# Local attention in 64x64 products over 128 keys, and the layer norm's scale in an eviction

**Profile.** One profiled execution on the slowest core, in us unless ns is written; L12 is line 12 of the kernel. 1 busy time (PEld: TensorE's weight loads), 2 busy tenths in 40 slices (PEclk: granted clock), 3 DMA queues, 4 the chain that ended last, 5 costly groups with the idle time before them and its releaser, 6 DMA issues. The chain is left out here.

```text
span 2133.3 us, 34371 instructions
## 1 busy us (share of the span) xinstructions
PE 1825.5 (86%) x9900; PEld 714.9 (34%) x9900; DVE 908.9 (43%) x1101; ACT 1302.0 (61%) x1542; POOL 508.2 (24%) x1063
## 2 busy tenths in 40 slices
PE   6899999999999996377778777389999999967997
PEld 3311111111111111155566566233333333343333
DVE  5206411010101102667767675446666667743322
ACT  4799999999999995255555455244444444411221
POOL 2333333333333332010000000133333343300000
PEclk9999999999999998578888887689999999987999
DMA  6660351000000001300000000700000000001111
GB/s 171 107 156 12 42 67 19 0 0 0 0 0 0 0 0 25 100 1 1 1 0 0 0 0 1 194 29 0 0 0 0 0 0 0 0 30 45 51 49 35
DMA packets 48307, 60.58 MB, mean 28 GB/s; under 512 B 10144, under 2 KB 41482, under 8 KB 47202
## 3 DMA queue, kind: packets, MB, share of 16 engines
q1 hardware_dynamic: 48258, 60.02, 12.1%
HBM read 51.77 MB, written 6.67 MB: 27 GB/s over the span
## 5 line engine op out<-in xcount | busy, mean ns | idle before, releaser
L400 ACT ACTIVATE a_probs<-a_psS 128x1536 f32<-128x1536 f32 x544 | 735.4, 1459 | 19.8 <-PE a_psS L639 18.5
L647 PE MATMUL a_acc<-a_probs,a_VS 128*32 128x512 f32 x3264 | 435.3, 605 | 0.0
L639 PE MATMUL a_psS<-a_QT,a_KT 64*128 64x512 bf16 x1638 | 327.1, 384 | 30.9 <-ACT a_probs L400 27.5
L1801 DVE TENSOR_TENSOR c_ring<-c_ring 128x1024 f32<-128x1024 f32 x160 | 235.3, 1502 | 114.2 <-ACT c_ring L1688 114.2
L516 DVE COPY a_accS<-a_acc 128x512 f32<-128x512 f32 x8 | 5.5, 691 | 641.2 <-PE a_acc L647 641.2
L1688 ACT ACTIVATE c_ring<-c_psS 128x1024 f32<-128x1024 f32 x176 | 179.7, 1021 | 91.6 <-PE c_psS L1906 54.0
L639 PEld LDWEIGHTS a_psS<-a_QT,a_KT 64*128 64x128 bf16 x1638 | 60.3, 93 | 435.6 <-ACT a_probs L400 190.8
L326 POOL COPY a_VS<-a_V 128x36 f32 x408 | 88.9, 218 | 437.6 <-PE a_acc L647 437.6
L1900 PE MATMUL c_psS<-c_QP,c_KT 64*128 64x512 f32 x712 | 189.9, 632 | 0.4 <-issue 0.4
L1945 PE MATMUL c_acc<-c_ring,c_VS 128*64 128x512 f32 x704 | 172.2, 606 | 2.2 <-ACT c_ring L1688 2.2
L322 POOL COPY a_KT<-a_K 128x256 bf16 x408 | 152.9, 400 | 61.0 <-PE a_psS L639 57.8
(11 more groups left out here) (339 smaller groups left out, 2333.2 us busy)
## 6 DMA issues: line engine op xcount, KB each, us to landing
a_K<-a_k_parts SPq DMA_DIRECT2D x36, 208.0 KB
a_K<-in_full_mask SPq DMA_DIRECT2D x4, 1664.0 KB, 13.6
c_mask<-in_full_mask SPq DMA_DIRECT2D x1, 6656.0 KB, 29.6
d_w<-in_d_w SPq DMA_DIRECT2D x24, 256.0 KB, 3.3
a_k_parts<-a_K SPq DMA_DIRECT2D x11, 384.0 KB
d_wb<-d_wscratch SPq DMA_DIRECT2D x8, 512.0 KB, 5.0
a_K<-a_tail SPq DMA_DIRECT2D x6, 416.0 KB
c_ctxT<-in_ctxT SPq DMA_DIRECT2D x1, 2496.0 KB, 14.6
```

The costliest lines, as they stand in the source:

```text
L400: act.activation(probs[:, k, :], psS[k % 2][:, :], ACT.Exp).then_inc(exps, 1)
L639: last = pe.matmul(psS[k % 2][:, r * HALF:(r + 1) * HALF], KT[rows, c, j // 2, :], QT[rows, half, j // 2, :], start=True, stop=True)
L647: last = pe.matmul(acc[SLOT * j:SLOT * (j + 1), half, :], VS[:, c, SLOT * j:SLOT * (j + 1)], probs[:, b // 3, b % 3 * HALF:(b % 3 + 1) * H ...
L1801: dve.tensor_tensor(dsum[:, :, cols], dsum[:, :, cols], probs[:, s, :, cols], ALU.add).then_inc(summed, 1)
```

**Old kernel.**

| what | value |
|---|---|
| time, median of 3 runs | 2139.96 us (2136.7 to 2142.51) |
| the profiled execution | 2135.01 us, span 2133.3 us |
| busy shares of the span | PE 86%, DVE 43%, ACT 61%, POOL 24% |
| local transformer, 1000 to 1050 us: busy | PE 36.84, DVE 37.08, ACT 27.15, POOL 5.26 us of 50 |
| granted TensorE clock there | 0.86 of full speed |

**Computes.**

```python
def local_attention(q, k, v):              # b, h, n, d = 1, 8, 1024, 64
    w = n // WINDOW                        # WINDOW = 64
    bq = q.reshape(b, h, w, WINDOW, d) * QK_SCALE
    ...
    bk, bv = (look_around(bk), look_around(bv))   # the window before and the own one
    ...
    sim = jnp.einsum('bhwid,bhwjd->bhwij', bq, bk)
    mask = (i < j) | (i > j + WINDOW) | (j == -1)
    sim = jnp.where(mask, -jnp.finfo(sim.dtype).max, sim)
    attn = jax.nn.softmax(sim, axis=-1)
    out = jnp.einsum('bhwij,bhwjd->bhwid', attn, bv)

def _layer(x, wqkv, qs, ksc, wo, lg, lb, w1, b1, w2, b2):
    h = shift_token(x)
    q, k, v = jnp.split(h @ wqkv, 3, axis=-1)
    ...
    q, k = rotary_xpos(l2norm(q) * qs, l2norm(k) * ksc)
    o = local_attention(q, k, v)
    x = x + o @ wo
    h = shift_token(x)
    h = (h - mu) / jnp.sqrt(var + 1e-05) * lg + lb
    a, g = jnp.split(h @ w1 + b1, 2, axis=-1)
    x = x + (a * jax.nn.gelu(g, approximate=False)) @ w2 + b2
```

**Modification.** Each window of 64 queries now meets only its 128 keys, in products of 64x64 blocks of the array with 128 columns; K is kept twice so that each window's keys lie side by side. Scores, band, exponentials and transposed probabilities are half as large, and come in one group instead of two, ahead of the projection. For the product with V, DMA makes a second copy of V, shifted by 64 tokens, in SBUF. The sums' eviction of o is cut in two. The layer norm's lg and lb are loaded one to a partition, and applied where h is evicted from its transpose.

```diff
+                    sp.dma_start(vs[0:WINDOW, c, :], v[WINDOW:P, (c - 1) % VRING, :]).then_inc(vs_ready[c], 16)
+                    sp.dma_start(vs[WINDOW:P, c, :], v[0:WINDOW, c, :]).then_inc(vs_ready[c], 16)
...
                 if on is not None:
-                    act.wait_ge(eT_done, on * 2 + 1)
-                    act.activation(eT[:, 0:LHEADS, :], psE[:, :].rearrange("p (c k) -> p c k", k=P), ACT.Copy).then_inc(eT_ready, 1)
+                    act.wait_ge(eT_done, on + 1)
+                    act.activation(eT[:, :, :], psE[:, :].rearrange("p (c k) -> p c k", k=P), ACT.Copy).then_inc(eT_ready, 1)
...
-                if on is not None:
-                    act.wait_ge(eT_done, on * 2 + 2)
-                    act.activation(eT[:, LHEADS:2 * LHEADS, :], psE[:, :].rearrange("p (c k) -> p c k", k=P), ACT.Copy).then_inc(eT_ready, 1)
...
-                    for j in range(2):
-                        f = slice(j * LHD, j * LHD + LHD)
-                        act.activation(qT[f, :, j, :], psQ[f, 0:INNER].rearrange("p (c k) -> p c k", k=P), ACT.Copy).then_inc(qkT_ready, 1)
...
+                    act.activation(qT[:, :, :], psQ[:, 0:INNER].rearrange("p (c k) -> p c k", k=P), ACT.Copy).then_inc(qkT_ready, 1)
+                    act.activation(kT[:, c % 2, :, WINDOW:WINDOW + P], keys, ACT.Copy).then_inc(qkT_ready, 1)
+                    act.activation(kT[:, (c + 1) % 2, :, 0:WINDOW], keys[:, :, WINDOW:P], ACT.Copy).then_inc(qkT_ready, 1)
...
-                    doa(dve.tensor_tensor(sims[:, (c - 1) % 2, 0:LPAIRS, :], psS[:, :, :], tb, ALU.add))
+                    doa(dve.tensor_tensor(sims[:, (c - 1) % 2, :, :], psS[:, :, :], tb, ALU.add))
                     dve.sem_inc(banded, 1)
-                if an is not None:
-                    doa(dve.reduce_max(smx[:, (c - 1) % 2, 0, 0:LPAIRS], sims[:, (c - 1) % 2, 0:LPAIRS, :], AX))
+                    doa(dve.reduce_max(smx[:, (c - 1) % 2, 0, :], sims[:, (c - 1) % 2, :, :], AX))
+                    doa(dve.tensor_scalar(smx[:, (c - 1) % 2, 1, :], smx[:, (c - 1) % 2, 0, :], -1.0, None, ALU.mult))
+                    dve.sem_inc(max_ready, 1)
...
-                if an is not None:
-                    dve.wait_ge(sims_done, an * 2 + 2)
-                    doa(dve.tensor_tensor(sims[:, (c - 1) % 2, LPAIRS:LHEADS, :], psS[:, :, :], tb, ALU.add))
-                    dve.sem_inc(banded, 1)
...
-                if an is not None:
-                    doa(dve.reduce_max(smx[:, (c - 1) % 2, 0, LPAIRS:LHEADS], sims[:, (c - 1) % 2, LPAIRS:LHEADS, :], AX))
...
-                    dof(dve.tensor_tensor(h[:, :], h[:, :], flat(lg[:, bass.ds(fn // TILES, 1), :]), ALU.mult))
-                    dof(dve.tensor_tensor(h[:, :], h[:, :], flat(lb[:, bass.ds(fn // TILES, 1), :]), ALU.add))
...
-                    dof(dve.tensor_copy(h2T[:, :], psX[:, 0:P]))
+                    dof(dve.tensor_scalar(h2T[:, :], psX[:, 0:P], lgT[:, bass.ds(fn // TILES, 1)], lbT[:, bass.ds(fn // TILES, 1)],
+                                          ALU.mult, ALU.add))
...
-                    doo(dve.tensor_tensor(heads(o[:, :]), heads(psV[:, :]), ssum[:, c % 2, 1, :].unsqueeze(2).to_broadcast([P, LHEADS, LHD]), ALU.mult))
+                    for j in range(2):
+                        each = "p (c j f) -> p c j f"
+                        last = dve.tensor_tensor(o[:, :].rearrange(each, j=2, f=LHD)[:, :, j, :], psV[:, :].rearrange(each, j=2, f=LHD)[:, :, j, :],
+                                                 ssum[:, c % 2, 1, j * LPAIRS:(j + 1) * LPAIRS].unsqueeze(2).to_broadcast([P, LPAIRS, LHD]), ALU.mult)
...
-                    for i in range(LPAIRS):
-                        pair, j = divmod(half * LPAIRS + i, 2)
-                        last = pe.matmul(psS[:, i, :], qT[:, pair, j, :], kT[:, pair, :], start=True, stop=True)
+                    for pair in range(LPAIRS):
+                        for w in range(2):
+                            for j in range(2):
+                                out, row = slice(WINDOW * w, WINDOW * (w + 1)), slice(LHD * j, LHD * (j + 1))
+                                last = pe.matmul(psS[out, j * LPAIRS + pair, :], qT[row, pair, out],
+                                                 kT[row, (c - 1) % 2, pair, WINDOW * w:WINDOW * w + P], start=True, stop=True)
...
-                    turn_probs(0)
-                if an is not None:
-                    pe.wait_ge(banded, an * 2 + 1)
-                    scores(1)
+                    for i in range(LHEADS):
+                        last = pe.transpose(psE[:, i * P:(i + 1) * P], e[:, i, :], ident[:, :])
...
-                        for w in range(2):
-                            last = pe.matmul(psV[:, f], eT[:, 2 * i + w, :], v[:, (c - 2 - (c + w) % 2) % VRING, f], start=(w == 0), stop=(w == 1))
+                        for w, vals in enumerate((vs, v)):
+                            out = slice(WINDOW * w, WINDOW * (w + 1))
+                            last = pe.matmul(psV[out, f], eT[:, j * LPAIRS + pair, out], vals[:, (c - 2) % VRING, f], start=True, stop=True)
```

More of the change, by code:

```diff
@@ L793, in local_transformer @@
         b2 = sb("b2", [P, LAYERS, DIM])
-        lg = sb("lg", [P, LAYERS, DIM])
-        lb = sb("lb", [P, LAYERS, DIM])
+        lgT = sb("lgT", [P, LAYERS])
+        lbT = sb("lbT", [P, LAYERS])
         qk_scale = sb("qk_scale", [P, 2, LAYERS, LHD])
@@ L798, in local_transformer @@
         tab = sb("tab", [P, LAYERS, TILES, 4, LHD])
-        band = sb("band", [P, TILES, 2 * P])
+        band = sb("band", [P, TILES, P])
         shift = sb("shift", [P, P])
@@ L814, in local_transformer @@
         t2 = sb("t2", [P, 2 * LHEADS, LHD])
-        qT = sb("qT", [P, LPAIRS, 2, P])
-        kT = sb("kT", [P, LPAIRS, 2 * P])
+        qT = sb("qT", [P, LPAIRS, P])
+        kT = sb("kT", [P, 2, LPAIRS, WINDOW + P])
         v = sb("v", [P, VRING, INNER])
-        sims = sb("sims", [P, 2, LHEADS, 2 * P])
+        vs = sb("vs", [P, VRING, INNER])
+        sims = sb("sims", [P, 2, LHEADS, P])
         smx = sb("smx", [P, 2, 2, LHEADS])
         ssum = sb("ssum", [P, 2, 2, LHEADS])
-        e = sb("e", [P, LHEADS, 2 * P])
-        eT = sb("eT", [P, 2 * LHEADS, P])
+        e = sb("e", [P, LHEADS, P])
+        eT = sb("eT", [P, LHEADS, P])
         o = sb("o", [P, INNER])
@@ L838, in local_transformer @@
         psV = ps("psV", [P, INNER])
-        psS = ps("psS", [P, LPAIRS, 2 * P])
+        psS = ps("psS", [P, LHEADS, P])
         psE = ps("psE", [P, 2 * HALF])
@@ L850, in local_transformer @@
         sq_ready, ss_ready, norm_ready = sem("sq"), sem("ss"), sem("norm")
+        vs_ready, scoring, v_seen = [sem(f"vs{i}") for i in range(VRING)], sem("scoring"), sem("v_seen")
         v_ready, rot_ready, qkT_done, qkT_ready = sem("v"), sem("rot"), sem("qkT_done"), sem("qkT_ready")
@@ L912, in _, with turn @@
                 n += load(b2[:, l], d["b2"][l].partition_broadcast(P), loaded)
-                n += load(lg[:, l], d["lg"][l].partition_broadcast(P), loaded)
-                n += load(lb[:, l], d["lb"][l].partition_broadcast(P), loaded)
+                n += load(lgT[:, l:l + 1], d["lg"][l:l + 1, :].rearrange("l p -> p l"), loaded)
+                n += load(lbT[:, l:l + 1], d["lb"][l:l + 1, :].rearrange("l p -> p l"), loaded)
             n += load(w1[:, :, :], d["w1"].rearrange("l p n -> p l n"), loaded)
             assert n == NLOAD, n
+            sp.wait_ge(zeroed, 1)
+            def turn(c, qn, an, on, fn, gn):
+                if qn is not None:
+                    sp.wait_ge(v_ready, qn + 1)
+                    sp.sem_inc(v_seen, 1)
+                    if gn is not None:
+                        sp.wait_ge(pv_done, gn + 1)
+                    sp.dma_start(vs[0:WINDOW, c, :], v[WINDOW:P, (c - 1) % VRING, :]).then_inc(vs_ready[c], 16)
+                    sp.dma_start(vs[WINDOW:P, c, :], v[0:WINDOW, c, :]).then_inc(vs_ready[c], 16)
+            turns(sp, turn)
         @block.gpsimd
@@ L921, in _ @@
             pool.memset(ones[:, :], 1.0).then_inc(ones_ready, 1)
-            for buf in (qT[:, :, :, :], kT[:, :, :], v[:, VRING - 1, :], x2prev[:, VRING - 1, :], m[:, :]):
+            for buf in (kT[:, 0, :, :], v[:, VRING - 1, :], x2prev[:, VRING - 1, :], m[:, :]):
                 step(pool.memset(buf, 0.0))
@@ L972, in turn @@
                     if an is not None:
-                        act.wait_ge(sims_done, an * 2 + 2)
+                        act.wait_ge(sims_done, an + 1)
                     act.wait_ge(qkT_done, qn + 1)
-                    for j in range(2):
-                        f = slice(j * LHD, j * LHD + LHD)
-                        act.activation(qT[f, :, j, :], psQ[f, 0:INNER].rearrange("p (c k) -> p c k", k=P), ACT.Copy).then_inc(qkT_ready, 1)
-                    act.activation(kT[:, :, c % 2 * P:c % 2 * P + P], psQ[:, INNER:2 * INNER].rearrange("p (c k) -> p c k", k=P),
-                                   ACT.Copy).then_inc(qkT_ready, 1)
```

(66 more changed lines are left out.)

**Outcome.** The kernel now needs 3.6% less time.

The changed kernel takes 2062.17 us (median of 4 runs, 2061.32 to 2063.87), beside 2138.33 us of the kernel before in the same comparison: a ratio of 0.9644 with a 95% interval of 0.9624 to 0.9663. That is 76 us less, where 55 us were forecast.

The account below looks back on a forecast made before the run. Bound by VectorE's ordered chain with stops for TensorE: 3.3 + 1.2 = 4.5 us on 12 full turns, 54 us, about 1 us on each of six shorter, less clock loss: 55 us off 2139.96, so 2085 us, range 2058 to 2112.

Parts of the forecast that it names:

- What bounds the stage: Local transformer: no busy engine, but VectorE's chain of short ordered operations with stops for TensorE; a full turn about 27.6 us.
- The second group: VectorE's second band add and maximum, 1.23 + 1.22 us, plus 1.09 us waiting for scores: about 3.5 us a turn, less 0.2.
- The layer norm: Two operations leave VectorE's chain, 2.3 us; the rotation inherits the stop behind GpSimd, so only 1.2 us a turn counted.
- The scores: TensorE's single score group ahead of the projection: 32 records of 64x64 in about 2 us again, no delay.
- The short turns: Six shorter turns, which lack the overlap: about 1 us saved on each.
- the halved work of ScalarE and TensorE: ScalarE's halved probabilities and TensorE's halved transposes: off the path, no gain counted.
- a lower clock: Some loss to a lower clock, subtracted from the summed gain, with no size of its own stated.

**Why the prediction was right in its direction and its main mechanism, and 21 us short.**

**The main cause.** The change made the kernel 76 us faster chiefly because it took the second group of four heads out of VectorE's ordered chain: a band add, a maximum, and the wait for TensorE's second score products between them. With that group put back whole, into buffers that nobody used, the kernel took 2109.13 us in place of 2062.17, 47 us more. With the add and the maximum alone put back, without the wait, it took 2086.19 us, 24 us more, so about half of the 47 was the stop. The layer norm's scale gave 14.7 us (2076.91 us with its two operations put back), and the quicker score products 11.9 us (2074.05 us with each issued twice). The three together are 73.6 of the 76 us; each was measured by itself, so the sum is a check and no proof.

**What bounds the stage: right.** The prediction said that no busy engine bounds the stage, but VectorE's chain. TensorE's busy time in the stage fell by 98 us, twice as much as VectorE's. Yet with 56 us of TensorE's work put back (the product with V four times over, the probabilities transposed twice; 299.70 us busy in place of 243.92) the kernel took 2074.69 us, only 12.5 us more.

**The second group: right.** It was priced at 3.5 us a turn, less 0.2 us for the cut eviction of o. In the trace the stretch of a full turn from the band add to GpSimd's next product, which held that group, shrank from 13.42 to 10.17 us, by 3.25, and the eviction cost 0.07. Adding up the two operations alone would have missed: the add partly hides a wait of 0.81 us for the shifted x that comes next in any case.

**The layer norm: right in kind, less in size.** The prediction counted 1.2 us of 2.3, because VectorE seemed held while GpSimd works and the rotation would inherit that; that it was half, no row said. The stretch from GpSimd's start to the rotated q and k shrank by 0.73 us. The rotation's first pair of products went from 0.76 us to 2.33 us; with GpSimd's products cut from 64 columns a head to 2, which leaves most of the cosine product out, they took 0.76 us again, and the kernel 2038.56 us. So the change left 23.6 us behind on this stop. The Trainium skill says in "SBUF — State Buffer", section "SBUF: two separate sides", that VectorE and GpSimd share a pair of ports as an exclusive lock, held for the whole instruction, which a VectorE operation with two SBUF inputs needs against a GpSimd operation that reads SBUF. The traces agree: before the change the layer norm's shift, with two SBUF inputs, took 1.15 us beside GpSimd's products, and 0.29 us in a later turn without them:

```profile
1147.09 1.15 DVE L1085 TENSOR_TENSOR b_h<-b_h,b_lb 128x128 f32<-128x128 f32 x1
...
1306.49 0.29 DVE L1085 TENSOR_TENSOR b_h<-b_h,b_lb 128x128 f32<-128x128 f32 x1
```

**The scores: wrong, to the good side.** The prediction took "about 2 us again, and no delay" for all scores in one group, so it counted no gain there, and mis-sized the term. The 32 records took 1.10 us, against 1.99 us for the 8 of the old half, although there are four times as many. VectorE's wait before its band add fell from 1.02 to 0.15 us, and the projection started earlier: 0.87 us a turn. With every score product issued twice the kernel lost 11.9 us of the gain again. The pair of 64-column products that ran at the same time in the trace before was the evidence, but it was read as enough to break even only. The Trainium skill's "TensorEngine Tiling (Array Packing)", section "Available Configurations", counts four independent tiles of 64x64; 32 records in 1.10 us, 34 ns each, agree with products side by side.

**The short turns: wrong.** The turns that fill and drain the pipeline were given about 1 us each, 6 us in all. The trace shows 11.3 us in three filling turns and 9.3 us behind the last full one. In the filling turns the second group of scores goes just as in a full turn: with that group put back whole they took 65.9 us in place of 58.6, 7.2 of the 11.3. In a draining turn the halved work of ScalarE and TensorE, which the prediction called off the path, is on it, since VectorE has little else to do. From one gated product m (the last step of the way up on VectorE) to the next, such a turn took 1330.14 - 1312.85 = 17.29 us before and 1257.43 - 1244.49 = 12.94 us after. Before the change VectorE waited there for the transposed h, which stood behind the long product with V on TensorE:

```profile
1320.64 4.96 PE L1217 MATMUL b_psV<-b_v,b_eT 128*128 128x64 f32 x32 [1.11 <-ACT b_eT L959]
...
1325.86 0.29 DVE L1103 COPY b_h2T<-b_psX 128x128 f32<-128x128 f32 x1 [2.52 <-PE b_psX L1221]
```

The same place after the change:

```profile
1254.25 0.41 DVE L1105 TENSOR_SCALAR b_h2T<-b_psX,b_lgT,b_lbT 128x128 f32<-128x128 f32 x1 [0.48 <-PE b_psX L1229]
```

That is 2.0 of the 4.35 us. Another 1.6 us is a wait for ScalarE ahead of it (2.36 us, then 0.78), which stood behind a second eviction of transposed probabilities. With the product with V four times over, the waits for the transposed h behind the full turns rose again, from 1.7 to 4.6 us.

**The sum.** The forecast was 54 us on the 12 full turns and 6 on the shorter ones, less about 5 for a lower clock. The full turns gave 52.0. That this is so close is partly luck: the larger score term and the smaller layer norm term nearly cancel, and the two turns at the loop's jump saved only 3.1 and 3.6 us. The shorter turns gave 20.6 in place of 6. The loss to a lower clock was subtracted with no row behind it. The mean granted clock did fall, from 0.81 to 0.76 in the stage, but in the ten full turns away from the jump the score products took 1.10 us every time (at 1114.08 us the granted clock was 1.00, the level of 2.4 GHz); only in the two at the jump were they at 0.50, the level of 1.2 GHz, and took 1.99 us. There the kernel before was slow too: its first score group took 3.02 and 3.49 us at 0.65 and 0.55, and 1.99 in the other full turns. So in the full turns no new loss to the clock shows. The profiled executions, which these parts are read from, are 72.8 us apart, 3.4 us less than the medians.

**What stays open.** The effects need not add up exactly: the 12.5 us of TensorE's work overlap with the others. ScalarE's halved work was not put back by itself. Neither were the copies of V by DMA tried by themselves; they land 2.3 us after their issue at the median, and are needed a turn later.

**What to carry to other kernels.**

Where one engine runs a pipelined turn in a fixed order, price a change by stretches of that engine's timeline, from one mark to the next, stops included: here two operations with the wait between them were worth 47 us and the two alone 24, while 56 us of TensorE's busy work were worth 12.5. When an operation is stretched by another engine, removing it can hand the stop to the next operation, as the layer norm's two handed it to the rotation here; ask what follows it. And give the turns that fill and drain a pipeline a sum of their own, as other engines' work can lie on the path there.

**What the runs showed that was not expected.**

A group of sixteen 64x64 products with 128 columns (32 records) took 1.10 us, less than four products of the full array with 256 columns, 1.99 us; the product with V went from 3.79 us in seven of the full turns (4.76 to 5.67 in the other five) to 1.15 us (1099.49 to 1100.64 us) at the same 32 records, each with 64 in place of 128 columns of weights and half the array's columns.

At the jump of the loop of four turns GpSimd's wait was 28.4 to 28.5 us before, where the other full turns have about 24.2; after the change it was 24.6 to 25.3, where the others have 19.3 to 19.8. The jump thus cost about 4 us before and 5 to 6 after, a price that the change did not lower. In the changed kernel VectorE stands still there for 2.7 us with no cause in the trace, and then waits 1.27 us for the transposed x and 1.05 for the scores, where the other turns have 0.81 and at most 0.17: TensorE is at a granted clock of 0.50 there.
